# Graph network kernel, count stage: block numbers of four groups in one register load, read on TensorE behind the accumulating matmuls

## The diff under test

Before, the numbers of two groups stand in one integer (`pair_block`), which each engine loads at the first group of a pair, and each of the four groups before and after the loop has a load of its own; on TensorE the load stands ahead of the six accumulating matmuls. Now DVE makes one more integer with the numbers of four groups, in the place of `blocks_before`; each engine loads it at the first group of four, in the loop and outside it, and takes the numbers out with shifts and masks. On TensorE the load stands behind the six matmuls, ahead of the wait for the stores.

```diff
+        four_blocks = blocks_before[:, :].bitcast(I32)
...
+        def one_of_four(eng, loaded, g, h):
+
+            if h == 0:
+                at_g = four_blocks[0:1, g:g + 1] if isinstance(g, int) else four_blocks[0:1, bass.ds(g, 1)]
+                loaded["four"] = eng.value_load(at_g, min_val=0, max_val=4369 * (NB - 1))
+            b = loaded["four"] & 15 if h == 0 else (loaded["four"] >> 4 * h) & 15 if h < 3 else loaded["four"] >> 12
             return b.with_bounds(min_val=0, max_val=NB - 1)
...
-            act.wait_ge(s["blocks_known"], 2)
+            act.wait_ge(s["blocks_known"], 3)
...
             def store_counts(g, h, counts):
-                b = block_of(nc.scalar, loaded, g, h % 2 == 0)
+                b = one_of_four(nc.scalar, loaded, g, h)
...
+            dve.wait_ge(s["blocks_known"], 2)
+            v.scalar_tensor_tensor(out=four_blocks[:, 0:G - 3], in0=pair_block[:, 2:G - 1], scalar=256.0,
+                                   in1=pair_block[:, 0:G - 3], op0=ALU.mult, op1=ALU.add
+                                   ).then_inc(s["blocks_known"], 1)
...
-            pe.wait_ge(s["blocks_known"], 2)
+            pe.wait_ge(s["blocks_known"], 3)
...
             def count_group(g, h, counts, same):
 
-                b = block_of(nc.tensor, loaded, g, h % 2 == 0)
                 u = h % 2
                 for k in range(GT):
                     pe.wait_ge(s["one_hots"], 2 * (g * GT + k + 1))
...
                 last.then_inc(s["group_counted"], 1)
+                b = one_of_four(nc.tensor, loaded, g, h)
                 for i, (a, z) in enumerate(COUNT_SLICES):
                     atleast(pe, s["counts_stored"], NS * (g - 1) + i + 1 if not isinstance(g, int) or g else 0)
```

More of the change, by code:

```diff
@@ L317, in block_of @@
                 b = loaded["two"] >> 4
+            return b.with_bounds(min_val=0, max_val=NB - 1)
+        def one_of_four(eng, loaded, g, h):
[3 more added lines that the diff above has]
+            b = loaded["four"] & 15 if h == 0 else (loaded["four"] >> 4 * h) & 15 if h < 3 else loaded["four"] >> 12
             return b.with_bounds(min_val=0, max_val=NB - 1)
```

## The computation

```python
# x: 1250 x 512; src, dst: 21250 edges
deg = segment_sum(ones, dst, n);  inv_deg = 1 / clip(deg, 1)
for l in range(3):
    neigh = segment_sum(h[src], dst, n) * inv_deg          # mean over neighbours
    h = h @ Ws_self[l] + neigh @ Ws_neigh[l] + bs[l]       # relu between layers
x = layernorm(x + h)
# then an edge network: a filter per edge, gathered rows, messages, segment_sum over src, mixing
x = layernorm(x + edge_network(x, ...))
```

## Baseline

| | |
|---|---|
| time, median of 3 runs | 1267.11 us (1266.54 to 1268.2) |
| the profiled execution's own time | 1266.41 us |
| its span | 1264.7 us |
| mean granted TensorE clock | 0.974 |
| first and last matmul of the count stage | 158.6 us and 369.1 us |
| busy, of the whole span | PE 89%, DVE 71%, ACT 59%, POOL 47% |

### Profiler output for the unedited kernel

One profiled execution on the slowest core, in us unless ns is written; L12 is line 12 of the kernel. 1 busy time (PEld: TensorE's weight loads), 2 busy tenths in 40 slices (PEclk: granted clock), 3 DMA queues, 4 the chain that ended last, 5 costly groups with the idle time before them and its releaser, 6 DMA issues.

```text
span 1264.7 us, 21985 instructions
## 1 busy us (share of the span) xinstructions
PE 1130.8 (89%) x4534; PEld 717.3 (57%) x4535; DVE 895.0 (71%) x2266; ACT 751.6 (59%) x1730; POOL 600.6 (47%) x605
## 2 busy tenths in 40 slices
PE   1888788888889999999977999999999999999865
PEld 0555544444458778778864555555555555555454
DVE  9999976666534422233368899998999899998615
ACT  3455555566551211130047988898888888898634
POOL 2677778783000000000016777776777777777400
PEclk9998999999999999999988999999999999999978
DMA  6221111110001110011054777777877878777712
GB/s 250 63 65 16 12 13 11 11 12 5 0 1 35 42 34 2 1 42 28 23 208 117 187 185 180 184 183 184 185 187 176 190 187 182 185 181 188 144 34 82
DMA packets 49789, 126.92 MB, mean 100 GB/s; under 512 B 10125, under 2 KB 16597, under 8 KB 49485
## 3 DMA queue, kind: packets, MB, share of 16 engines
q0 software_dynamic: 33408, 99.40, 34.9%
q1 hardware_dynamic: 16330, 26.85, 6.3%
HBM read 66.88 MB, written 10.92 MB: 62 GB/s over the span
## 4 chain that ended last, share of the span: by engine, by line
PE 44%; DMA 15%; DVE 15%; issue 12%; POOL 7%; ACT 3%; DVEq 1%; POOLq 1%; ACTq 0%
DMA agg<-sums_sb 15%; PE ps L1309 11%; PE ps L1198 9%; PE ps L1267 7%; DVE spread L924 5%; POOL hid L518 3%; DVE oh_dst L985 3%; PE ps L1397 3%; PE ps L1398 3%; PE ps L1384 2%; POOL rows L473 2%; DVE oh_own L983 2%; PE ps L1217 2%; POOL rec_f L510 2%; PE ps L1273 2%
## 5 line engine op out<-in xcount | busy, mean ns | idle before, releaser
L473 POOL DMA_INDIRECT rows<-node_rows,gather_idx x184 | 195.2, 1061 | 74.9 <-POOL gather_idx L468 36.7
L1384 PE MATMUL ps<-WF,hid 128*128 128x512 f32 x552 | 193.9, 460 | 0.0
L1398 PE MATMUL ps<-msg,hot 128*128 128x512 f32 x368 | 187.8, 592 | 0.0
L1397 PE MATMUL ps<-msg,hot 128*128 128x512 f32 x368 | 187.6, 591 | 0.0
L742 ACT ACTIVATE msg<-msg,rec 128x128 f32<-128x128 f32 x552 | 179.2, 388 | 3.6 <-DVE msg L1109 3.4
L644 ACT ACTIVATE AT_r<-ps 128x512 f32 (+1 forms) x276 | 125.3, 527 | 87.7 <-PE ps L1273 87.7
L522 POOL MEMSET agg<- 128x5120 f32 x1 | 4.4, 4366 | 342.0 <-PE ps L1198 342.0
L1267 PE MATMUL ps<-oh_dst,oh_own 128*128 128x512 bf16 x552 | 116.4, 347 | 35.7 <-DVE oh_dst L985 24.3
L1309 PE MATMUL ps<-GN,AT_r 128*128 128x512 f32 x600 | 143.2, 393 | 3.4 <-DVE GN L907 3.4
L486 POOL DMA_DIRECT2D agg<-sums_sb x92 | 91.6, 996 | 88.7 <-DMA agg<-sums_sb 78.3
L459 POOL DMA_INDIRECT edge_slots<-erec_b,row_i x96 | 118.3, 1232 | 29.2 <-issue 29.2
(11 more groups left out here) (215 smaller groups left out, 2104.8 us busy)
## 6 DMA issues: line engine op xcount, KB each, us to landing
agg<-sums_sb POOLq DMA_DIRECT2D x92, 512.0 KB, 4.7
x_in<-in_x SPq DMA_DIRECT2D x18, 256.0 KB, 3.5
raw<-in_L_gnn_Ws_neigh SPq DMA_DIRECT2D x3, 1024.0 KB, 6.9
edge_slots<-pads SPq DMA_DIRECT2D x8, 368.0 KB, 10.0
rec<-edge_slots SPq DMA_DIRECT2D x1, 2944.0 KB, 9.6
rows<-node_rows,gather_idx POOLq DMA_INDIRECT x184, 3.7
node_rows<-TAB SPq DMA_DIRECT2D x10, 256.0 KB, 2.6
out<-X SPq DMA_DIRECT2D x9, 256.0 KB
```

What stands on the lines that cost most here:

```text
L473: pool.indirect_dma_start(out=rows[:, h, k, :], out_offset=None, in_=table[:, :], in_offset=bass.IndirectOffsetOnAxis(ap=gather_idx[:, h, ...
L1384: last = mm(ps[:, 2 + k % 2, :], hid[:, h, h_part, k * P:(k + 1) * P], WF[:, w_part, :, :], start=False, stop=(j == 2))
L1397: mm(ps[:, bank, :], own, msg[:, k, M_SA:M_SA + 4, :], start=first, stop=last_k)
L1398: mm(ps[:, bank + 1, :], own, msg[:, k, M_SA + 4:M_ALL, :], start=first, stop=last_k).then_inc(s["edges_summed"], 1)
```

## Measured

New time over old: 0.9864, so faster.

| | before | after |
|---|---|---|
| time, median | 1267.65 us (1266.54 to 1269.35, 4 runs) | 1250.6 us (1250.2 to 1250.7, 4 runs) |
| ratio, 95% interval | | 0.9864 [0.9847, 0.9881] |
| span of the profiled execution | 1264.7 us | 1249.0 us |
| one-hot matmuls, first start to last start | 158.6 to 368.4 us | 159.1 to 351.0 us |
| first matmul of the degrees, behind the stage | 370.8 us | 353.4 us |

The change makes the kernel 17.05 us faster (the kernel before has a fourth run here, hence 1267.65 us).

A forecast was written before the change was run, and what follows sets the result against it. In the count stage no engine was full; in-order TensorE stood still once per pair of groups. Gains of 19 to 25 us in 21 turns, plus 2, less 0.3, gave 1267.1 - 23 = 1244 us, 8 in 10 between 1237 and 1257.

The forecast's parts named there:

- the gap was the load's and not DVE's: Count stage, TensorE: its standstill once per pair of groups comes from the register load, though the trace names DVE's one-hots.
- What is removed: TensorE's gaps of 0.53 and 0.90 us, 1.43 us per four groups, 21 times over: 30 us.
- the loop's branch: Start of a loop turn on TensorE: 0.37 us of the gap stays, some may hide; 0.3 us in the sum.
- What the remaining load leaves open: TensorE's one load per turn, behind six matmuls of 1.25 us: mostly covered, 0.1 to 0.3 us left open.
- the chain of sums and stores: TensorE's sums and ACT's stores: floor of about 1.7 us per group against 2.3 us now, so little taken back.
- The sum: Gain per loop turn: 1.43 - 0.3 - 0.2 = 0.9 to 1.2 us, 19 to 25 us in 21 turns.
- The eight groups outside the loop: Groups of the count stage before and after the loop: a gain of some 2 us.
- DVE's added operation: DVE's extra work for the integer of four groups: a cost of 0.3 us.
- the layers: Work behind the count stage: runs on TensorE without a gap and starts earlier by as much as the stage gains.

## Review

### Why the prediction came out right in sign and range, and too high in size

**The cause of the gain.** TensorE executes a register load in its own order, in the sequencer that also issues its matmuls. Before the change the load stood ahead of a group's six matmuls, when nothing was queued: the load of 0.31 us with the register work around it left TensorE without matmuls for 0.53 and 0.90 us in every four groups. Behind the six matmuls it runs beside them. With only that line moved and two loads for every four groups kept, the kernel took 1250.65 us, as much as with the whole change (1250.6 us; before 1267 to 1268 us). With only the number of loads cut and the placement as before it took 1259.02 us. So the placement is the main cause: by itself it gives the whole gain of some 17 us, and one load instead of two then gives nothing that could be measured. The two overlap, though: the number by itself gives 9.3 us, and the placement then the other 8.4 us. ScalarE's part of the change adds nothing to the gain: with its loads put back to pairs the kernel took 1248.29 us.

**That the gap was the load's and not DVE's,** though the trace named DVE's one-hots as what ended it: right. With the load moved and the one-hots untouched the gaps went.

**What is removed: forecast 1.43 us per turn of four groups, less 0.3 us for the loop's branch.** The two groups that lost a gap became 0.88 and 0.99 us shorter, 1.87 us, so this term was too small. Two things make up the difference. The gap had been read from the ends of matmuls (0.53 and 0.90 us), while the weight loads' rows say 0.72 and 1.10 us for the same gaps; from their end to the next group's start it was 0.70 and 1.09 us in the mean of the 21 turns before and is 0.03 and 0.33 us after, 1.42 us less with the branch still in. The rest, 0.45 us, is that the sums of these two groups follow their six matmuls and each other more closely; which wait gave that was not separated. The 0.3 us for the turn's edge came out: with loads and register work out of the loop, the last group of a turn still needed 0.29 us more than the others (0.98 against 0.69 us from its sums to the next six); whether that is the branch alone no row separates.

**What the remaining load leaves open: forecast 0.1 to 0.3 us.** This is the step that failed. The load did start early, 0.3 us behind the first of the six matmuls, as forecast from the register work seen at 307.1 us, beside the six that began at 306.73. But load, assertion and the register work for the first sum lasted as long as the six matmuls, and its group's sums came 0.41 us late. Those sums then stood 0.37 us apart instead of 0.19, another 0.29 us, which stayed when the stores were cut short and went when the load was taken out (0.70 us instead of 0.98). I read it as the register work for each sum showing between them, as the sequencer had no lead left. The load costs its own group 0.70 us. With the number taken from the loop's counter in place of the load, and all other register work kept, a turn of four groups took 7.93 us instead of 8.40: net of what the other groups win back, the load costs 0.47 us a turn.

**That the chain of sums and stores takes back little.** The prediction gave the chain of TensorE's sums and ScalarE's stores a floor of 1.7 us per group. The two figures it was made from, 0.7 us to a store's start and 1.36 us for three stores, add up to 2.06 us, and the floor was too low: with the load gone altogether and all register work kept, the mean group took 1.98 us (7.93 / 4). Only when the register work left the loop too did three groups of four take 1.68 us. With the stores cut to 128 columns the turn fell from 8.40 to 7.79 us. In the changed kernel this chain shows in the third group of a turn, which got 0.37 us longer (2.05 against 1.68 us), a term that the sum did not have. The length of the stores is only part of it: with the short stores that group still took 1.89 us.

**The sum.** As written, 1.43 - 0.3 - 0.2 us gives 0.93 us a turn, the low end of the stated 0.9 to 1.2 us; the forecast of 23 us took the middle. Measured: 1.87 - 0.70 - 0.37 = 0.80 us a turn, 17.0 us (21 x 0.81) instead of 19 to 25. That the total lies so near the 0.93 us is in part luck: what is removed was forecast 0.7 us too small, and the two costs together 0.9 us too small. The eight groups outside the loop gave 0.8 us in these two traces instead of 2 (first four 9.67 to 8.96, last four 6.71 to 6.59 us), but a kernel with the same code on TensorE as the changed one needed 9.69 us for its first four, so that single traces do not settle this term. The stage began 0.5 us later; DVE's added operation took 0.24 us. The degrees, the work behind the stage, began 17.3 us earlier than before, and 17.05 us arrived in the time: what the stage gained passed to the end, as forecast, though the layers are not without a gap on TensorE, as the prediction had them (it stands still for 1.89 us ahead of a run of 120 matmuls).

**Why the page's spans differ by 15.7 us only.** In the two profiled executions 1.6 us of the 17.3 were lost again between the stage and the end, 1.3 of them by the granted clock. The windows of the kernel before and after at the same place in the work, at the start of a run of 120 matmuls of the first layer (columns: window, length, then busy time and instructions of PE, PEld, DVE, ACT and POOL, granted clock, DMA share, GB/s):

```profile
428.90:438.00 9.10, 9.07 (x42) 7.21 (x41) 4.97 (x5) 3.94 (x6) 0.00 (x0) 1.00 0.35 108
```

```profile
411.60:421.00 9.40, 9.40 (x37) 7.63 (x36) 5.06 (x5) 3.63 (x5) 0.00 (x0) 0.82 0.40 121
```

The second stretch mixes two levels, 0.50 (1.2 GHz) from 413 to 415 us and 1.00 (2.4 GHz) from 416 us on. TensorE had stood still for 1.89 us shortly before, in both kernels alike. That run of 120 took 27.78 us at full clock and 29.10 us with the dip. Nothing ties the dip to the change: with the placement alone changed, which is as fast, the same run took 27.80 us, and of the eight profiled executions three show the dip (29.07 to 29.10 us).

**What stays open.** How the 0.91 us a turn of register work (7.93 us with it in the loop, 7.02 us without) divides between TensorE and ScalarE, and between shifts and addresses. A form in which the addresses are worked out ahead of the waits was not tried.

### What to carry to other kernels

A register load on the engine that bounds the stage should stand behind work already queued, and its value should be needed only after that work; the number of loads matters less than where they stand (9.3 and 17.7 us here, each changed alone). Look beside the load for register work that follows a wait, such as an address made from the loaded number: it is in no busy time, but it costs time in the chain between two engines (0.91 us a turn here, on both engines together). When a gap carries the name of an engine that has itself been waiting, look at the sequencer's own records before believing it.

### What the runs showed of the hardware

- A register load in TensorE's sequencer took 0.30 us (0.28 us in ScalarE's), the register work behind it 0.15 us, the assertion 0.02 us. One load in a turn of four groups cost 0.76 us ahead of a group's six matmuls (turn of 8.69 us) and 0.47 us behind them (8.40 us), against the same turn without one (7.93 us). A second load behind them cost 0.08 us (8.48 us).
- Three sums take 0.69 us to the next group when they follow at 0.19 us, and 0.98 us when they stand 0.37 us apart behind a load, on the same instructions.
- TensorE's granted clock was 0.50 (1.2 GHz) at the start of the stage, behind 4.5 to 5.4 us without matmuls, and came back to 1.00 (2.4 GHz) after 3 to 4 us in one execution and 5 us in another. The later return goes with 0.9 us more up to the fourth group.
- The Trainium skill, "Perfetto Trace Analysis", section "Per-engine timelines", says that an instruction of the sequencer alone waits for its semaphores in the sequencer, and that the next one is fetched only once it is done, while a matmul is pushed into a queue and waits there. By that rule, register work placed behind a wait stands still with it and cannot be done ahead. The runs here are in line with it, though no row shows the wait itself: with the waits kept and that work out of the loop, the turn was 0.91 us shorter (7.93 to 7.02 us).
